# A bank moved, a copy moved, and nine more unread products in an eight-core transformer block

## What was changed

Half 1 of the output product goes to the bank of "g0" instead of "h0"; "g0" had v0 three places before, so the wait ahead of out 0 1 is for the copy of v0. The first gate then waits until half 1 was added to X, and the first value product waits as every other unit does. The copy of the first mixed half of group 0 (m0a) goes from DVE to ACT, ahead of the exponentials of group 1, and a cast of weights ("high", 0, 11, 0) goes from there to behind the copy of the turned probabilities of group 1. Four more unread products stand in the gap ahead of the second attention (`WARM_A`), and 12 instead of 7 at its end.

```diff
--- before.py
+++ after.py
@@ -22,7 +22,7 @@
 
 
 WARM = 12
-WARM_A = (10, 2)
+WARM_A = (14, 2)
 WARM_START = (8, 6)
 
 
@@ -30,7 +30,7 @@
     5), ("scores", 0), ("queries", 6), ("queries", 7), ("keep_clock", 3), ("keep_clock", 1), ("scores", 1), ("turn",
     0), ("values", 0), ("keep_clock", 1), ("keep_clock", 1), ("keep_clock", 1), ("out", 0, 0, 1), ("turn", 1),
     ("out", 0, 2, 3), ("values", 1), ("out", 1, 0, 1), ("out", 1, 2, 3), ("out", 0, 4, 5, 6, 7), ("out", 1, 4, 5, 6,
-    7), ("keep_clock", 6), ("keep_clock", 1))
+    7), ("keep_clock", 12))
 CAUSAL_ACT = (("deviation", 1), ("rows",), ("queries",), ("exp", 0), ("turned",), ("exp", 1), ("weighted",),
     ("deviation", 2))
 CAUSAL_DVE = (("latents",), ("keys", 0), ("keys", 1), ("max", 0), ("queries",), ("divide", 0), ("max", 1), ("divide",
@@ -911,8 +911,8 @@
     ("out", 0), ("turn", 2), ("out", 1), ("out", 2))
 ATTENTION_TURNS = ("q0", "k0", "q1", "k1", "p0a", "p0b", "m0a", "m0b", "p1a", "p1b", "m1a", "m1b")
 ATTENTION_ACT = (("rows", 0), ("rows", 1), ("rows", 2), ("queries", 0), ("keys", 0), ("rows", 3), ("high", 0, 10, 0),
-    ("high", 0, 10, 1), ("exp", 0, 0), ("exp", 0, 1), ("keys", 1), ("values", 0), ("probs", 0), ("high", 0, 11, 0),
-    ("exp", 1, 0), ("exp", 1, 1), ("values", 1), ("probs", 1), ("high", 0, 11, 1), ("mix", 1, 0), ("high", 0, 12, 0),
+    ("high", 0, 10, 1), ("exp", 0, 0), ("exp", 0, 1), ("keys", 1), ("values", 0), ("probs", 0), ("mix", 0, 0),
+    ("exp", 1, 0), ("exp", 1, 1), ("values", 1), ("probs", 1), ("high", 0, 11, 0), ("mix", 1, 0), ("high", 0, 11, 1), ("high", 0, 12, 0),
     ("high", 0, 12, 1), ("high", 0, 13, 0), ("high", 0, 13, 1))
 FFN_ACT = (("x_high",), ("high", 1, 0, 0), ("gelu", 0), ("high", 1, 0, 1), ("high", 1, 1, 0), ("high", 1, 1, 1), ("high", 1, 2, 0),
     ("gelu", 1), ("high", 1, 2, 1), ("hidden", 0), ("high", 1, 3, 0), ("high", 1, 3, 1), ("gelu", 2), ("hidden", 1),
@@ -921,7 +921,7 @@
     ("straight", 2), ("sums", 2), ("floor", 2), ("rotate", 2), ("straight", 3), ("sums", 3), ("floor", 3), ("max", 0, 0), ("negate", 0, 0),
     ("max", 0, 1), ("negate", 0, 1), ("rotate", 3), ("scale", 1), ("invert", 0, 0), ("divide", 0, 0), ("queries", 1),
     ("invert", 0, 1), ("divide", 0, 1), ("probs", 0), ("max", 1, 0), ("negate", 1, 0), ("max", 1, 1), ("negate", 1, 1),
-    ("mix", 0, 0), ("mix", 0, 1), ("low", 0, 10, 0), ("invert", 1, 0), ("divide", 1, 0), ("invert", 1, 1),
+    ("mix", 0, 1), ("low", 0, 10, 0), ("invert", 1, 0), ("divide", 1, 0), ("invert", 1, 1),
     ("divide", 1, 1), ("probs", 1), ("low", 0, 10, 1), ("mix", 1, 1), ("low", 0, 11, 0))
 FFN_DVE = (("x_low",), ("low", 0, 11, 1), ("low", 0, 12, 0), ("low", 0, 12, 1), ("low", 0, 13, 0), ("low", 0, 13, 1), ("hidden", 0), ("low", 1, 0, 0),
     ("low", 1, 0, 1), ("low", 1, 1, 0), ("low", 1, 1, 1), ("hidden", 1), ("low", 1, 2, 0), ("low", 1, 2, 1), ("hidden", 2),
@@ -962,7 +962,7 @@
     turn_no = {n: i for i, n in enumerate(TURNS)}
     NT = len(TURNS)
 
-    TURN_DVE = [t for t in TURNS if t in ("x0", "x1", "q1", "p0b", "p1b", "m0a", "m0b", "m1b", "n0")]
+    TURN_DVE = [t for t in TURNS if t in ("x0", "x1", "q1", "p0b", "p1b", "m0b", "m1b", "n0")]
     TURN_ACT = [t for t in TURNS if t not in TURN_DVE]
 
     def sb(name, shape, dt=F32):
@@ -1131,7 +1131,7 @@
 
     def out_bank(l, half):
 
-        return proj[(l * NU + unit_no[("wo", "h0")[half]]) % 3]
+        return proj[(l * NU + unit_no[("wo", "g0")[half]]) % 3]
 
     def wait_turn_read(eng, l, name):
 
@@ -1738,7 +1738,7 @@
                 if a == 0 and half == 0:
                     bank_free(l, "wo")
                 elif a == 0:
-                    pe.wait_ge(v_ready.sem, v_ready.at(l, 2))
+                    pe.wait_ge(v_ready.sem, v_ready.at(l, 1))
 
                 def between(t):
                     if t == 2:
@@ -1753,7 +1753,7 @@
 
             keep_clock(out_of("h0"), WARM)
             if l == 0:
-                bank_free(l, "g0")
+                pe.wait_ge(x_added.sem, x_added.at(l, 1))
                 pe.wait_ge(rows_loaded.sem, 16 * 2)
                 for i in range(2):
                     ins = nc.tensor.transpose(out_of("g0")[:, i * P:(i + 1) * P], by_row[:, i], ident[:])
@@ -1780,7 +1780,7 @@
                 unit = f"{name}{j}"
                 g = l * NCH + C_W1 + 2 * j + (name == "h")
                 n = width(g)
-                if unit == "h0":
+                if unit == "g0":
                     pe.wait_ge(x_added.sem, x_added.at(l, 1))
                 else:
                     bank_free(l, unit)
```

## The computation

```python
def reference(x, ctx_512, ...):
    x = x + _L0_xattn_ref(_layernorm(x), ctx_512, ctx_512, ...)   # 16 heads over 2048 rows of context
    x = x + _L0_attn_ref(_layernorm(x), ...)                      # causal, 8 heads, latent keys and values
    x = x + _L0_ffn_ref(_layernorm(x), ...)
    return x

def _L0_ffn_ref(x, Wqkv, q_scale, k_scale, Wo, ln_g, ln_b, W1, b1, W2, b2):
    for i in range(6):
        x = attn_layer(shift_tokens(x), Wqkv[i], q_scale[i], k_scale[i], Wo[i]) + x
        x = ffn_layer(shift_tokens(x), ln_g[i], ln_b[i], W1[i], b1[i], W2[i], b2[i]) + x
    return x

def attn_layer(x, Wqkv, qs, ksc, Wo):          # x is (4, 128, 512), 16 heads of 64
    q, k, v = split(x @ Wqkv)                  # each 1024 wide
    q = rotary(l2norm(q) * qs); k = rotary(l2norm(k) * ksc)
    out = local_attention(q, k, v)             # softmax(q k * 8 + mask) v
    return out @ Wo

def ffn_layer(x, g, bln, W1, b1, W2, b2):
    a, gate = split((layernorm(x) * g + bln) @ W1 + b1)
    return a * gelu(gate) @ W2 + b2
```

## Where the time went without the edit

| | before |
|---|---|
| time, median of 2 runs | 645.01 us (644.77 to 645.25) |
| the profiled execution, time | 629.31 us |
| its span, slowest core | 627.5 us (cores: 623.3 to 627.5) |
| PE busy | 589.4 us (94%) |
| DVE busy | 403.7 us (64%) |
| ACT busy | 304.8 us (49%) |
| mean granted clock, by core | 0.945 to 0.951 |
| chain that ended last | PE 65%, ACT 4%, DVE 1% |

### Profiler output for the unedited kernel

The page is one execution under the profiler, slowest core; times in us unless marked ns, Lnnn a source line. Parts: engine busy times, 40 slices in busy tenths (PEclk is TensorE's granted clock), DMA queues, the critical chain, the costliest instruction groups (busy, mean ns, idle before and its releaser), DMA issues.

```text
span 627.5 us, 9882 instructions; the slowest of 8 cores (623.3 to 627.5 us)
## 1 busy us (share of the span) xinstructions
PE 589.4 (94%) x3824; PEld 435.6 (69%) x3824; DVE 403.7 (64%) x610; ACT 304.8 (49%) x585; POOL 106.0 (17%) x104
## 2 busy tenths in 40 slices
PE   7898899998989989999899998999899999999897
PEld 4765668785754565888758876687658776787657
DVE  4477867665335566657667486768768686859651
ACT  4332236552202555536654375745765375746721
POOL 2210000000007300027000270007100350008010
PEclk9998999999989888888888899999999999999999
DMA  6801006025408954987348974699558994697000
GB/s 201 219 1 67 1 29 237 9 69 166 171 11 267 310 180 139 294 288 224 133 134 263 322 228 143 208 303 305 183 167 274 317 317 135 208 314 250 12 0 9
DMA packets 65849, 111.50 MB, mean 178 GB/s; under 512 B 6202, under 2 KB 18094, under 8 KB 65804
## 3 DMA queue, kind: packets, MB, share of 16 engines
q1 hardware_dynamic: 65804, 110.88, 56.1%
HBM read 110.74 MB, written 0.13 MB: 177 GB/s over the span
## 4 chain that ended last, share of the span: by engine, by line
PE 65%; ACT 4%; DVE 1%; issue 0%; DVEq 0%
PE proj L1596 22%; PE proj L1622 8%; PE proj L1612 8%; PE proj L1623 8%; PE score L1596 4%; ACT prob L1262 3%; PE proj L1585 3%; PE score L1705 2%; PE turnb L1691 2%; PE turnb L1714 2%; PE proj L1634 1%; PE turnb L1805 1%; PE turnb L1727 1%; PE score L1698 1%; DVE rowmax L1446 1%; PE turnb L1766 1%
## 5 line engine op out<-in xcount | busy, mean ns | idle before, releaser
L1483 DVE TENSOR_TENSOR ring_raw_as<-ring_raw,ring_hi 128x1024 fp32r<-128x1024 f32 (+1 forms) x64 | 69.1, 1130 | 1.4 <-ACT ring_hi L1284 1.4
L1356 POOL TENSOR_TENSOR turned_half<-straight,cur_tab 128x512 f32<-128x512 f32 x24 | 35.5, 1479 | 188.2 <-ACT straight L1243 187.8
L1284 ACT CAST ring_hi<-ring_raw 128x1024 fp32r<-128x1024 f32 (+1 forms) x64 | 59.3, 977 | 0.0
L1622 PE MATMUL proj<-ring_hi,x_hi 128*128 128x512 f32 x120 | 50.6, 422 | 0.2
L1596 PE MATMUL proj<-ring_raw,xt 128*128 128x512 f32 x96 | 49.4, 665 | 1.2 <-DVE xt L1386 1.1
L1483 DVE TENSOR_TENSOR chunk_low<-chunk,ring_hi 128x1024 fp32r<-128x1024 f32 (+1 forms) x44 | 48.8, 1154 | 1.2 <-ACT ring_hi L1284 1.2
L1262 ACT ACTIVATE prob<-score,negmax,rnorm 128x128 f32<-128x128 f32 x96 | 42.5, 461 | 12.4 <-DVE negmax L1454 12.4
L1612 PE MATMUL proj<-ring_hi,x_lo 128*128 128x512 f32 x120 | 47.0, 405 | 0.0
L1364 POOL TENSOR_TENSOR rnorm<-ss,minus_half 128x8 f32<-128x8 f32 x24 | 44.1, 1839 | 2.6
L1284 ACT CAST ring_hi<-chunk 128x1024 fp32r<-128x1024 f32 (+1 forms) x44 | 41.8, 996 | 1.3 <-DMA chunk<-in_L_ffn_W_dram 1.3
L527 DVE TENSOR_REDUCE partmax<-score_a 128x4 f32<-128x2048 f32 x16 | 36.6, 2290 | 8.1 <-PE score_a L738 8.1
(11 more groups left out here) (240 smaller groups left out, 1333.1 us busy)
## 6 DMA issues: line engine op xcount, KB each, us to landing
ring_raw<-in_L_ffn_Wqkv_dram SPq DMA_DIRECT2D x24, 1024.0 KB, 6.1
ring_raw<-in_L_ffn_W_dram SPq DMA_DIRECT2D x18, 1024.0 KB, 10.1
chunk<-in_L_ffn_W_dram SPq DMA_DIRECT2D x16, 1024.0 KB, 9.7
chunk<-in_L_ffn_Wqkv_dram SPq DMA_DIRECT2D x12, 1024.0 KB, 6.0
ring_raw<-in_L_ffn_Wo_dram SPq DMA_DIRECT2D x6, 1024.0 KB, 8.8
chunk<-in_L_ffn_Wo_dram SPq DMA_DIRECT2D x6, 1024.0 KB, 8.2
ring_raw<-in_L_ffn_W_dram SPq DMA_DIRECT2D x8, 684.0 KB, 9.7
chunk<-in_L_ffn_W_dram SPq DMA_DIRECT2D x4, 684.0 KB, 5.4
```

What stands on the lines that cost most here:

```text
L1284: nc.scalar.copy(high_slot(g)[at], raw[g % SLOTS][at]).then_inc(chunk_high.sem, 1)
L1356: nc.gpsimd.tensor_tensor(turned_half[:, r % 2].rearrange("p (h d) -> p h d", h=HALF), straight[:, r % 2].rearrange("p (h d) -> p h d", h= ...
L1483: nc.vector.tensor_tensor(low_part[g % SLOTS][at], raw[g % SLOTS][at], high_slot(g)[at].bitcast(F32), ALU.subtract).then_inc(chunk_low.sem, 1)
L1622: nc.tensor.matmul(dst, hi_lhs[:, t], hi[:, t, 0:n], start=first and t == 0, stop=False)
```

## A guess before measuring

PE was taken to bound the six layers, busy 94% of the span. Removed waits (6.3 us) and a clock kept up by unread products (1.2 us) sum to 7.5 us: 645.0 - 7.5 = 637.5 us, range 631.5 to 643 us.

## Measured

Faster: a run takes 3.4% less time than it did.

The kernel after the change took 638.45 us in the median of 11 runs (623.21 to 640.5), the kernel before, timed beside it, 645.16 us in the median of 10 (644.46 to 681.62). The ratio of the comparison is 0.9661, with a 95% interval of 0.9619 to 0.9702: 3.4% faster.

What follows compares the result with a forecast made beforehand.

Steps and rivals of the forecast that it cites:

- the unread products: Around the second attention: four ahead move nothing, five at its end keep the clock from falling; counted 1.2 us.
- the level of departure: Whole kernel: the forecast started from 645.0 us and took off 7.5 us, giving 637.5 us.
- a longer stretch: Whole kernel, slower side: denser PE draws 80 us more at about 0.81, costing 15 us, ending at 652 us.
- The waits of the layer: Six layers: waits of 6.7 and 4.9 us go, some 0.6 us a layer returns waiting for DVE; 6.3 us gained.
- The four products ahead of the second attention: Unread products in the gap ahead of the second attention: they fill a wait and move nothing.
- The cast of weights behind the probabilities: On ACT: the moved cast falls into idle time; no cost counted.

## Review

### Why the prediction was wrong

**The main cause of the measured 3.4%.** The comparison sets 645.2 us before against 623.2 us after, 22 us. Most of it, 15 to 16 us, is a difference in granted clock between the executions compared; the change itself is worth about 6 us, 0.9%. With the kernel before and after timed side by side on another chip, at nearly the same granted clocks, the medians were 628.9 and 623.3 us, a ratio of 0.991 with ranges that don't overlap. In the first comparison, executions at like clocks lay 6.1 us (629.31 and 623.21) and 6.4 us (645.08 and 638.64) apart. The other 15 to 16 us are what lies between two levels of the granted clock. After the change, executions with all cores at 0.945 or more took 623.2 us, those with some cores near 0.90 took 638.6. That the executions of the kernel before at 645 us had such cores too is concluded, since their clocks aren't on record: the profiled one, at 0.945 to 0.951, took 629.3 us, and the kernel before with the nine unread products added took 644.6 us once, with four cores at 0.903 to 0.915. Nothing in the runs shows that the change moved that level: the unread products alone gave 1.0 us, and the clocks of both kernels were alike by core where they ran side by side. It isn't excluded for the first chip, where the faster level came in two of 11 executions after the change and one of 11 before. Why a core stands at one level or the other is open.

**The step that failed: the level of departure.** The prediction took 7.5 us off 645.0 us, gave 637.5, and treated the reduced clock only as a risk for the slower side, 652 us. But the profile that it started from was of an execution at 629.31 us beside times of 645 us, so the kernel before had two levels 16 us apart, and a comparison could fall across them either way. With 623.2 us as the lower level after, the range of 631.5 to 643 us contained the one level (638.6) and missed the other. That the overall median of the 11 executions, 638.45 us, lies within 1 us of the forecast is no luck, since most executions on both sides were of the slower level; but the ratio of 0.966 crosses the levels, and for a crossing to the faster side the prediction had no term. Its price for a longer stretch was too high as well: it gave 15 us for 80 us more at 0.81, where a layer of the kernel before took 80.9 us at 0.81 and 69.2 us at full clock, 11.7 us more.

**The waits of the layer: right in kind, a little large in size.** The prediction said that 11.6 us of waits in the six layers, for the copy of the mixed heads and for the copy of v1, would go, and that about half would come back as a wait for the division on DVE, 0.6 us a layer, with a gain of 1.3 us a layer at reduced clock and 0.9 us at full clock, 6.3 us in all. The trace shows 1.06 and 0.82 us, from the first maximum of group 1 to the first addition to X; two layers at 0.81 and four at full clock make 2 x 1.06 + 4 x 0.82 = 5.4 us. The kernel with the moves and without the unread products gained 5.4 us. The new wait is 4.7 us in the profiled execution after, 5.3 us where only the moves were made. Its cause is as predicted: the second four transposes follow the division. They begin 0.15 us behind its end, in both layers looked at, where the prediction let them begin with it; that is most of what the gain at reduced clock fell short.

**Which of the two moves matters: not asked, and it is the bank.** With only the bank moved the kernel gained 4.8 us, and the wait for the mixed heads (7.0 us) stayed as it was. At full clock a layer took 11.17 us between the two instructions before, 10.34 with the bank alone and 10.35 with both moves. With only the copy of m0a moved it took 11.18 us where the clock held: the copy's share is nothing, since PE merely arrives earlier at the next obstacle, the copy of v1 before and the division after. In the median that kernel even lost 6.5 us. Its two waits had become one of 1.87 us, behind which the granted clock fell to 0.50 in some layers, at 1.6 us each; on the slowest profiled core it did so in four layers. The prediction added both waits and took off what the division holds back, so its sum was near, though only one of the two mattered.

**The unread products: right in the wait and on the cores whose clock fell, not shown for the kernel.** The prediction counted 1.2 us for a clock that no longer falls behind the second attention. On the slowest cores of the two profiles the clock went from 0.73 and 0.71 to 1.00, the gap of PE from 2.0 to 0.9 us, and the work at 215 us was 1.1 us ahead. But in the profile before four of the eight cores had no fall there at all (1.00 throughout), and the slowest of those took 626.7 us where the slowest core took 627.5, so that without the fall alone the slowest core could end no more than 0.8 us earlier in that execution. Alone, the nine products gave 1.0 us at ranges that overlap, which is as much as the same program differed from itself. The four products ahead of the second attention moved nothing, as predicted: the gap behind that attention ended at 184.4 us before and 184.5 after on these cores. The Trainium skill's page "TensorE: Matmul & The Clock Gate", Part 1, tells of the clock as gated down to 1.2 GHz after idling and released by activity; the trace agrees on four cores of the kernel before, with 0.50 behind a gap of 2.0 us; the four others stayed at 1.00 behind the same gap.

**The cast of weights behind the probabilities: right.** The prediction let it fall into idle time of ACT, and no wait of PE for the parts of these chunks appeared.

### What to carry to other kernels

Before a sum is taken off a time, ask at which granted clock that time was measured: if the profiled execution and the timed ones differ by more than the change can bring (629.3 and 645.1 us here), forecast both levels, and judge a result only between executions or cores of like clock. Two waits in a row on the same engine are not two gains: ask which chain ends behind them. Here moving one bank, so that a product no longer waited behind the exponentials, gave 4.8 us of the 5.4 that both moves gave, a difference within the noise. Removing the earlier wait alone merely joined both into one of 1.9 us, and that kernel lost 6.5 us.

### What the runs showed of the hardware

- The clock is reduced to 0.81 in patterns that belong to the chip and the execution. In the first comparison each profiled core had one long stretch (on the slowest core of the kernel before from 196 us to 357 us), in the same program on another chip six short ones. The page "TensorE: Matmul & The Clock Gate" of the Trainium skill, Part 1, tells of a peak-current limit at 13/16 of full clock, set for a whole die once three of its cores run dense products and held while the load lasts. The level agrees (0.81), and not the rest: with PE busy for 254.6 of the last 265 us the clock was 1.00 there, and cores of one die differed (0.947 and 0.948 on cores 0 and 1, 0.902 and 0.904 on cores 2 and 3, in one execution after the change). The measurement decides here.
- A layer of the kernel before took 80.9 us at 0.81 and 69.2 us at 1.00: 17% more time for a clock lower by 19%.
- A wait of 1.87 us in one piece was followed by a granted clock of 0.50 for 3 us in 25 of 48 layers (six layers on each of eight cores), at 1.6 us each. The waits of up to 1.2 and 0.9 us that it replaced had been apart, and in the kernel before no layer had such a fall behind them.
- Behind PE's gap of 2.0 us at the end of the second attention the clock fell to 0.50 on 28 of 40 cores (five profiles, on three chips or states of a chip), for 3 to 10 us. With the unread products the gap was 0.9 us or less, and it fell there on none of 24.
- Two dies of one chip ran the same program with medians of 620.2 and 606.2 us, at mean clocks of 0.949 and 0.987.
